# Graph layer with experts: the edge stage's weight preparation reordered on ScalarE, GpSimd and VectorE

**Profiler page.** How to read it: one execution, slowest core, us unless ns; L and a number is a source line. 1 busy time by engine, 2 the same in 40 slices (tenths; PEclk the granted TensorE clock), 3 DMA queues, 4 the chain that set the end, 5 groups by cost and what they waited for, 6 DMA issues and landing times. The chain is left out here.

```text
span 2826.8 us, 43753 instructions
## 1 busy us (share of the span) xinstructions
PE 2522.8 (89%) x12401; PEld 1263.4 (45%) x12401; DVE 2231.1 (79%) x4866; ACT 1375.2 (49%) x2117; POOL 974.0 (34%) x1067
## 2 busy tenths in 40 slices
PE   8787156579999999999999999999999999939997
PEld 7766022234444444444444444444444444414443
DVE  6787298677888888888888888888888888638885
ACT  4422224366666655666555555566666655301110
POOL 5647376312222223223222223222232322214444
PEclk6579567789999999999999999999999999969999
DMA  7899667511222122222222211111111111159997
GB/s 292 324 284 243 244 230 270 203 30 42 68 64 68 61 64 67 67 67 67 67 67 63 62 60 60 58 52 51 55 54 54 50 49 52 52 169 309 284 288 196
DMA packets 319435, 346.68 MB, mean 123 GB/s; under 512 B 213577, under 2 KB 214097, under 8 KB 317968
## 3 DMA queue, kind: packets, MB, share of 16 engines
q1 hardware_dynamic: 280336, 254.82, 31.0%
q0 software_dynamic: 39040, 91.19, 10.0%
HBM read 158.34 MB, written 164.16 MB: 114 GB/s over the span
## 5 line engine op out<-in xcount | busy, mean ns | idle before, releaser
L1183 PE MATMUL l_ps_out<-weights,l_f_hi 128*128 128x512 f16 x5056 | 1505.2, 379 | 0.0
L1183 PE MATMUL l_ps_out<-weights,l_f_lo 128*128 128x512 f16 x2528 | 959.0, 379 | 0.0
L1183 PEld LDWEIGHTS l_ps_out<-weights,l_f_hi 128*128 128x128 f16 x5056 | 489.1, 98 | 562.4 <-issue 1.4
L1234 ACT ACTIVATE work<-l_ps_agg,g_mid 128x512 f32<-128x512 f32 x316 | 201.1, 695 | 570.8 <-PE l_ps_agg L1175 570.8
L1127 POOL DMA_INDIRECT slot_dram<-work,l_place x79 | 82.0, 1038 | 1042.3 <-DVE l_place L1384 994.1
L1183 PEld LDWEIGHTS l_ps_out<-weights,l_f_lo 128*128 128x128 f16 x2528 | 247.3, 98 | 298.8 <-issue 0.8
L1592 PE MATMUL x_ps_y<-x_w_hi,x_hT 128*128 128x512 f16 x768 | 238.2, 382 | 23.6 <-issue 9.8
L1260 ACT CAST l_f_hi<-work 128x1024 f16<-128x1024 f32 x158 | 166.8, 1055 | 156.4 <-DVE work L1312 156.4
L1317 DVE TENSOR_TENSOR l_f_lo<-work,l_f_hi 128x1024 f16<-128x1024 f32 x158 | 192.6, 1219 | 16.9 <-ACT l_f_hi L1260 16.9
L1248 ACT ACTIVATE l_side<-l_ps_agg,g_mid 128x512 f16<-128x512 f32 x316 | 202.3, 707 | 0.0
L874 PE MATMUL e_ps<-e_normal,e_weight 128*128 128x512 f32 x196 | 114.2, 746 | 97.4 <-issue 70.0
(11 more groups left out here) (299 smaller groups left out, 3991.6 us busy)
## 6 DMA issues: line engine op xcount, KB each, us to landing
slot_dram<-s_cleared SPq DMA_DIRECT2D x5, 6144.0 KB
part_dram<-e_part SPq DMA_DIRECT2D x98, 256.0 KB, 4.7
x_x<-slot_dram SPq DMA_DIRECT2D x96, 256.0 KB, 4.3
n_x<-in_x SPq DMA_DIRECT2D x80, 256.0 KB, 6.9
work<-in_x SPq DMA_DIRECT2D x79, 256.0 KB, 2.7
out<-weights SPq DMA_DIRECT2D x79, 256.0 KB
slot_dram<-n_cleared SPq DMA_DIRECT2D x72, 256.0 KB, 5.7
g_expert_w<-in_expert_w SPq DMA_DIRECT2D x16, 1024.0 KB, 6.9
```

The source lines that it names most:

```text
L1183: mm = pe.matmul(ps_out[b][:, :], lhs[b][:, f, cols], split_rows(c, rhs, ch, f), start=first and f == fs[0] and ch == 0 and part == 0, sto ...
L1234: done = act.activation(y[g][:, j, :], flat(ps_agg[b]), ACT.Abs, bias=c.mid[:, 2 * g + j:2 * g + j + 1], scale=20.0)
```

**Old kernel.**

| what | before |
|---|---|
| time, median of 3 runs | 2831.38 us (2825.34 to 2832.46) |
| the profiled execution | 2828.59 us, span 2826.8 us |
| PE / DVE / ACT / POOL busy over the span | 89% / 79% / 49% / 34% |
| 440 to 480 us (inside the edge stage): DVE / POOL / PE / ACT busy | 35.35 / 26.67 / 23.60 / 17.40 us of 40 |
| the same stretch: DMA busy share, rate, granted TensorE clock | 0.79, 270 GB/s, 0.74 |
| first gather of the stage, last product of the stage | 337.7 us, 546.8 us |

**Computes.**

```python
h = layernorm(x)                                   # per node, 512 features
HW = h @ W
e = leaky_relu((HW @ a[:512])[row] + (HW @ a[512:])[col], 0.2)
att = softmax of e over the edges of one row
agg = segment_sum(att[:, None] * h[col], row)      # the edge stage
out = silu(agg) @ base_w.T + einsum('nip,oip->no', b_splines(agg), spline_w)
x = x + out
x = x + experts(layernorm(x))                      # 16 experts, capacity 750
```

**Modification.** Four things move, all in the edge stage. ScalarE's magnitude passes over the nine weight pieces no longer stand ahead of its first group; three of them follow its copies in each of the groups 0, 1 and 2. VectorE's four folds move from ahead of the first statistics and groups 0 to 2 into groups 1 to 4, and the making of the scale moves two groups later. ScalarE's high part of piece n stands ahead of its copies in group n+5 (before: behind its copies in group n+3), and VectorE's low part of piece n in group n+6 (before: n+4), the last one behind all groups. GpSimd's deviation for the next group stands between the fifth and the sixth gather of a group (before: each group's deviation ahead of the seven gathers).

```diff
-            def gather(g, h):
-                for b in range(U):
+            def gather(g, h, buffers):
+                for b in buffers:
 ...
-            def step(g, k, h, ok):
+            def deviation(g, h):
                 pool.wait_ge(mv_ready, g + 1)
                 pool.wait_ge(normal_ready, past(U * (g - 1)))
 ...
                 pool.tensor_tensor(rstd[h][:, :], ve[h][:, :], mhalf[:, :], ALU.pow).then_inc(rstd_ready, 1)
+
+            def step(g, k, h, ok):
                 if ok(g + 2):
-                    gather(g + 2, h)
+                    gather(g + 2, h, range(5))
+                if ok(g + 1):
+                    deviation(g + 1, 1 - h)
+                if ok(g + 2):
+                    gather(g + 2, h, range(5, U))
 
             for g in range(2):
-                gather(g, g)
+                gather(g, g, range(U))
             pool.wait_ge(zeroed, 2)
+            deviation(0, 0)
             groups(pool, step)
 ...
         def _(dve):
 ...
-                if g < 3:
-                    dve.wait_ge(sized, 2 * g + 5)
-                    fold(g + 1)
-                if g == 1:
+                if 1 <= g <= CH:
+                    dve.wait_ge(sized, 2 * g + 1)
+                    fold(g - 1)
+                if g == 3:
                     dve.wait_ge(sized, NPC)
                     dve.tensor_reduce(top[:, :], tops[:, :], AX.X, ALU.max).then_inc(top_ready, 1)
-                if g == 2:
+                if g == 4:
                     dve.wait_ge(top_row, 1)
                     dve.tensor_reduce(topT[:, :], ps_top[0:1, 0:P], AX.X, ALU.max).then_inc(topT_ready, 1)
-                if g == 3:
+                if g == 5:
                     scales()
-                if 4 <= g < 4 + NPC:
-                    weights_low(g - 4)
+                if g >= 6:
+                    weights_low(g - 6)
 ...
-            dve.wait_ge(sized, 3)
-            fold(0)
             statistics(0, 0, 0)
             groups(dve, step)
+            for n in range(G - 6, NPC):
+                weights_low(n)
 
         def _(pe):
             def step(g, k, h, ok):
-                if g == 2:
+                if g == 4:
 ...
-                if g == 3:
+                if g == 5:
 ...
         def _(act):
+            def size(n):
+                act.wait_ge(c.weights_loaded[n], 16)
+                act.wait_ge(sized, n)
+                act.activation(c.spare[:, 0:2, :].bitcast(BF16).rearrange("p a (b d) -> p (a b) d", d=D), w[n][:, :, :], ACT.Abs,
+                               accum_out=tops[:, n:n + 1]).then_inc(sized, 1)
+
+            def weights_high(n):
+                hi, _ = split_piece(c, n)
+                act.wait_ge(third_ready, 1)
+                act.wait_ge(folded, 2 * CH)
+                act.wait_ge(w_low, n)
+                act.activation(hi, w[n][:, :, :], ACT.Copy, scale=factor(n)[:, :]).then_inc(w_high, 1)
+
             def step(g, k, h, ok):
+                if 5 <= g < 5 + NPC:
+                    weights_high(g - 5)
                 for b in range(U):
                     act.wait_ge(summed, g * U + b + 1)
                     act.wait_ge(stored[b], 16 * g)
                     act.copy(part[b][:, :], ps[b][:, :]).then_inc(copied, 1)
-                if 3 <= g < 3 + NPC:
 ...
-            for n in range(NPC):
-                act.wait_ge(c.weights_loaded[n], 16)
 ...
+                if g < 3:
+                    for n in range(3 * g, 3 * g + 3):
+                        size(n)
+
             groups(act, step)
```

More of the change, by code:

```diff
@@ L884, in step @@
                     act.copy(part[b][:, :], ps[b][:, :]).then_inc(copied, 1)
-                if 3 <= g < 3 + NPC:
[L886 to L891, removed]
-            for n in range(NPC):
-                act.wait_ge(c.weights_loaded[n], 16)
-                act.wait_ge(sized, n)
-                act.activation(c.spare[:, 0:2, :].bitcast(BF16).rearrange("p a (b d) -> p (a b) d", d=D), w[n][:, :, :], ACT.Abs,
-                               accum_out=tops[:, n:n + 1]).then_inc(sized, 1)
+                if g < 3:
+                    for n in range(3 * g, 3 * g + 3):
+                        size(n)
             groups(act, step)
```

**Outcome.** The kernel now needs 1.5% more time.

| | before | after |
|---|---|---|
| time, median of 4 runs each | 2831.92 us | 2872.93 us (2870.09 to 2878.85) |
| ratio, 95% interval | | 1.0148 (1.0131 to 1.0165) |
| span of the profiled execution | 2826.8 us | 2868.9 us |
| normalization of group 0 / 6 / 13 starts at | 362.23 / 446.73 / 538.84 us | 356.89 / 452.15 / 580.64 us |
| groups 6 to 12, start to start | 13.6 to 13.7 us (the last 10.27 us) | 18.2 to 18.6 us (the last 17.72 us) |

The change made the kernel 1.5% slower. The last normalization of the edge stage starts 580.64 - 538.84 = 41.8 us later, and the span is 42.1 us longer: all of it lies in this stage. Of the 41.8 us, 5.4 us are there by group 6 and 36.4 us come in the seven steps from group 6 to group 13.

The account below looks back on a forecast made before the run. VectorE's in-order stream was taken to bound the edge stage. About 4 us gained from group 6 through 13, less about 3 us lost by normalization 6, left some 1 us gained in 2831: 2830 us, between 2823 and 2837.

Parts of the forecast that it names:

- The wait for ScalarE's high part goes: Middle groups of the edge stage: VectorE's 1.49 us wait in 13.65 us goes, leaving 12.16 us.
- A new wait of about 0.5 us ahead of the statistics, 12.7 us a group: Middle groups: VectorE waits for the last two gathers; 0.95 us saved per group, 5.7 us from group 6 to 12.
- The start loses what the missing first fold gains: Groups 0 to 6: group 0 some 4 us sooner, group 1 20 us after it, normalization 6 about 3 us later.
- The step to group 13 some 2 us longer for its low part: End of the edge stage: group 13 newly holds a 2.35 us low part and loses some 2 us.
- The loop of deviation, two gathers, landing and statistics: Middle groups: landing near 6 us makes 14 us or more each, about 2840 us in all; chance of slower 0.06.

**Why the prediction was wrong.**

The main cause: the change puts GpSimd's deviation for the next group ahead of the last two gathers, and so these two join a loop with VectorE's statistics: statistics, deviation (2.1 us), sixth gather, seventh gather, landing, next statistics. In it VectorE's low weight part and the normalizations behind it hold the sixth gather for 4.9 us, and the turn takes 18.5 us where a group took 13.65 us before. The last normalization of the stage comes 41.8 us later than before, and 36.4 us of that come in the seven steps from group 6 to group 13, where the loop turns with the held gather. Three measurements bear this out. With the deviation among the gathers as the only change to the kernel before, the time was 1.0151 times before, against 1.0148 for the whole change. With the deviation put back behind all seven gathers and the rest of the change kept, the ratio fell to 1.0029 (2845.39 us). With one gather behind the deviation in place of two, a group took 15.2 us and the kernel 2849.17 us.

The steps of the prediction, one by one:

- The wait for ScalarE's high part goes: right. It was 1.49 us a group before and does not occur after.
- A new wait of about 0.5 us ahead of the statistics, 12.7 us a group: this is the step that failed. The wait was 5.6 to 6.4 us, the group 18.4 us, and instead of a gain of about 4 us from group 6 on there was a loss of 36.4 us. That VectorE would wait for the last gathers was right; what the wait costs was wrong, for two reasons. First, the loop was not added up, although the forecast quoted a last gather that lands 6.6 us after its issue. With that landing, a gather of 0.95 us as most are, and the other parts as the changed kernel has them, a turn takes 2.46 (statistics ready to sixth gather) + 0.95 + 0.31 (to the seventh) + 6.6 + 4.93 (statistics) = 15.25 us, a wait of about 3 us; 12.7 us would need a landing of about 4 us. Second, no price was put on a gather that VectorE holds up, though the two gathers were moved to where VectorE runs its low part: the sixth took 4.91 us. With the low and high parts taken out of the groups it took 1.42 us, the seventh landed 3.9 us after issue and not 5.9, and a group took 12.9 us. Against that, the turn of the changed kernel is 5.6 us longer: 3.5 us are the held gather and 2.0 us the later landing.
- The start loses what the missing first fold gains: right in kind, a little short in size. Group 0 came 5.3 us sooner (forecast: 4), group 1 19.7 us after it (forecast: 20), and normalization 6 came 5.4 us later than before (forecast: 3).
- The step to group 13 some 2 us longer for its low part: it took 17.7 us against 10.27 us, since it stood in the same loop.
- The loop of deviation, two gathers, landing and statistics was named as the strongest way to a slower kernel, with a landing near 6 us, a group of 14 us or more and a time of 2840 us, and the chance of a slower kernel was put at 0.06. The landing stayed at 5.9 us, so this was the case that came, and its price was too low by the held gather.

The kernel before showed the missing term. In its timeline, 342 to 350 us, two gathers of group 0 run beside the two instructions of a fold on VectorE:

```profile
343.10 2.29 DVE L796 TENSOR_TENSOR weights<-weights 128x2048 f32<-128x2048 f32 x1 [7.00 <-ACT spare L896]
...
344.00 2.21 POOL L774 DMA_INDIRECT e_got<-in_x,g_col_l  x1 [0.30 <-issue]
...
345.42 2.29 DVE L798 SCALAR_TENSOR_TENSOR weights<-weights 128x2048 f32<-128x2048 f32 x1
346.51 2.02 POOL L774 DMA_INDIRECT e_got<-in_x,g_col_l  x1 [0.30 <-issue]
```

They take 2.21 and 2.02 us, and the gathers just ahead of them 0.94 and 0.95 us. In the groups of that kernel the last gather is over before the low part starts, so the rows of its middle groups show nothing of this.

The Trainium skill bears on the held instructions in two places. The Trainium skill, SBUF — State Buffer, section "Who interferes with whom", states that a VectorE instruction with two SBUF inputs contends with a GpSimd instruction that reads SBUF. The trace agrees: with the deviation back behind seven gathers, GpSimd's small addition took 1.86 us beside the low part, which reads two SBUF tensors; in the changed kernel, beside the weight tiles, which read one, it took 0.34 to 0.41 us. The same page of the Trainium skill, section "A bandwidth-pool intuition that's wrong (but worth ruling out)", tells of a DMA whose descriptors GpSimd writes, beside a VectorE copy: it was blocked until the end of the VectorE instruction plus about 115 ns. Of the gathers held to the end of the normalizations the trace agrees: in the changed kernel one ran from 487.70 to 492.61 us, and the seven normalizations ended at 489.22 + 3.27 = 492.49 us, 0.12 us before. Other held gathers ended later after the instruction that held them: the two beside the fold above ended 0.82 us after the instruction in which they had started.

What stays open: why the normalizations that follow the low part without a gap go on holding a gather that the low part caught, while gathers that start among normalizations alone mostly take no more than 1.42 us (two took 1.97 and 2.79 us); and why a gather with the same 0.64 us offset into the low part took 2.75 us in one group and 5.01 us in the next, with the deviation moved alone. Open too is why the seventh gather lands after 5.9 us and not 3.9 us when the sixth was held. Behind a held gather it is issued 492.92 - 489.22 = 3.7 us after the first normalization beside it, and not 493.92 - 492.03 = 1.9 us, so it may meet more of the stores of the group just normalized; that was not tried by itself.

The rest of the change, without the deviation's place, was also no gain: 1.0029 times before (1.0017 to 1.0042). With the wait for the high part gone, VectorE's low part comes sooner after the statistics and meets GpSimd's deviation, which it holds for some 1.5 us; a group took 13.9 to 14.3 us against 13.65 us. The later passes and folds put normalization 6 at 453.57 us there against 446.73 us before, another 6.8 us.

**What to carry to other kernels.**

Before an instruction is moved ahead of transfers on an in-order queue, follow what the transfers then wait for, round to the instruction itself: if the transfers feed the work that the moved instruction waits for, their issue and landing become part of a loop that was not there. Price an instruction at its new place by rows that show it beside the work it will meet there: on GpSimd, beside VectorE's instructions with two tensor inputs, a gather of 0.95 us can take 2 to 5 us. A dose test (one gather behind the moved instruction in place of two) tells such a loop from a cost that is merely nearby.

**What the runs showed of the hardware.**

A GpSimd gather of 128 rows by index, 0.95 us to issue when alone, took 4.9 to 5.0 us in all seven groups of the changed kernel in which it started inside VectorE's scalar_tensor_tensor on 128x2048 (the low part) that seven tensor_scalar normalizations followed without a gap. With the deviation moved alone this was so in seven groups of nine; in the other two it took 2.75 and 3.01 us. Where the two instructions of a fold held it, it took 1.8 to 2.9 us, and 4.6 us in three of four cases where it started in the second one and the normalizations came right behind. While the gather from 487.70 to 492.61 us was held the DMA engines moved nothing; the last two columns of these windows of the changed kernel are the DMA busy share and GB/s (before them busy time and count of PE, its weight loads, VectorE, ScalarE and GpSimd, and the granted clock):

```profile
488.00:490.00 2.00, 0.14 (x1) 0.17 (x2) 2.00 (x3) 0.59 (x1) 2.00 (x1) 0.50 0.00 0
490.00:492.00 2.00, 2.00 (x3) 0.97 (x4) 2.00 (x6) 1.48 (x2) 2.00 (x1) 0.50 0.00 0
```

GpSimd's power on 128x7 took 1.5 us, and 3.5 to 3.6 us where it started inside a fold.
